# Skip products of a two-layer graph attention kernel, issued tile by tile in the middle of each layer

## What was changed

The skip products leave the tail. Each of the 25 tiles gets a product of its own in slots between the scans of blocks 3, 4, 5 and 6 (from slot 116 to slot 260, every fifth slot, beginning ten slots behind a block's end), in a part of PSUM bank 7, which the scans use too. A product waits for the read of the one before, and for the end of the scan before it. In layer one ScalarE copies each product, in the slot after, over the tile's columns of `xT`, which nothing else in the layer reads any more; in layer two VectorE adds it to the tile of `x_rows`. The next scan's first transpose into that bank waits for the reads.

```diff
--- before.py
+++ after.py
@@ -52,7 +52,7 @@
 ENDS = 97
 LATE_TILE, MASK_TILE = 10, 12
 PE_AHEAD = 1
-SKIP_SLOT, SKIP_EVERY = 5, 3
+SKIP_BLOCK, SKIP_AFTER, SKIP_EVERY = 3, 1, 5
 T_AHEAD = 2
 LATE_ENDS, LATE_ROWS, LATE_DST, LATE_MASKS = 1, 1, 6, 7
 LATE_BIAS_2, LATE_SKIP = 3, 5
@@ -74,6 +74,8 @@
 assert RING > SPAN + max(SIZES) + S_SLOTS + 1 and CHUNKS < 4 * RING
 assert LATE_ROWS + 2 * (ROW_SETS - 1) < LATE_DST and LATE_MASKS + T_AHEAD + 2 <= MASK_TILE
 assert LATE_MASKS + 2 + BINS <= SIZES[0] + S_SLOTS
+SKIP_AT = tuple(STARTS[j] + o for j in range(SKIP_BLOCK, NBLK) for o in range(S_SLOTS + SKIP_AFTER, SIZES[j] - 2, SKIP_EVERY))[0:BINS]
+assert len(SKIP_AT) == BINS
 
 
 def group(g):
@@ -157,8 +159,7 @@
         bias_rows = tmp([G * F])[0:BP + BR]
         bias_top = tmp([G * F], bf16)[0:BP + BR]
 
-        tmp = lender(table_f[:, 0:MASK_TILE, :].rearrange("p t c -> p (t c)"))
-        skip = tmp([BINS, F])
+        skip = xT[:, :].rearrange("p (t f) -> p t f", f=F)
         tmp = lender(table_f[:, MASK_TILE:BINS, :].rearrange("p t c -> p (t c)"))
         h_out = [tmp([G, F]) for _ in range(2)]
 
@@ -245,6 +246,7 @@
         bank_h1 = ps[:, 2, :]
         bank_p = [ps[:, 3, :], ps[:, 4, :]]
         bank_b = ps[:, 5, :]
+        bank_k = ps[:, 7, 0:P]
         bank_w = ps[:, 7, :]
 
 
@@ -323,10 +325,9 @@
                 yield (t if t < STEPS else None), ((j, t - STARTS[j + 1]) if j is not None else None), range(c, c + n)
                 t, c = t + 1, c + n
 
-        def skip_group(t, late):
-
-            g, rest = divmod(t - STEPS - SKIP_SLOT - late, SKIP_EVERY)
-            return g if rest == 0 and 0 <= g < NGR else None
+        def skip_tile(a, late):
+
+            return SKIP_AT.index(a - late) if a is not None and a - late in SKIP_AT else None
 
 
         by_dve = [False] * STEPS
@@ -592,6 +593,10 @@
                         if l == 0 and k == 0:
                             act.wait_ge(S["masks_ready"], 1)
                         nc.scalar.copy(acc[:, k, :], zeros[:, :]).then_inc(S["acc_clear"], 1)
+                    k = skip_tile(a, 1)
+                    if l == 0 and k is not None:
+                        act.wait_ge(S["skip_mm"], k + 1)
+                        nc.scalar.copy(skip[:, k, :], bank_k).then_inc(S["skip_read"], 1)
                     if s is not None:
                         scan(l, *s)
                     for c in cs:
@@ -734,19 +739,17 @@
                 nc.tensor.matmul(bank_u[n % NB][:, 0:CW], ones_b[:, :], bias3[:, l, :],
                                  start=False, stop=True).then_inc(S["t_mm"], 1)
 
-            def make_skip(l, g):
-
-                t0, k, _ = group(g)
-                pe.wait_ge(S["alpha_ready"], (l + 1) * STEPS)
-                if l == 0 and g == 0:
+            def make_skip(l, k):
+
+                n = l * BINS + k
+                if n == 0:
                     pe.wait_ge(S["wskip_ready"], 1)
                     pe.wait_ge(S["weights_in"], 16 * N_WEIGHT_DMA)
-                if g >= 2:
-                    pe.wait_ge(S["skip_read"], l * NGR + g - 1)
-                for t in range(k):
-                    last = nc.tensor.matmul(bank_x[g % 2][:, t * P:(t + 1) * P], xT[:, (t0 + t) * P:(t0 + t + 1) * P],
-                                            wskip[:, l, :], start=True, stop=True)
-                last.then_inc(S["skip_mm"], 1)
+                else:
+                    pe.wait_ge(S["skip_read"], n)
+                pe.wait_ge(S["scan_step"], (l * NBLK + BLOCK_OF[SKIP_AT[k]]) * SCAN_LINKS)
+                nc.tensor.matmul(bank_k, xT[:, k * P:(k + 1) * P], wskip[:, l, :], start=True, stop=True
+                                 ).then_inc(S["skip_mm"], 1)
 
             def step_t(l, t, b, count):
 
@@ -783,6 +786,8 @@
                     last.then_inc(S["row_tp"], 1)
                 if piece == 2:
                     pe.wait_ge(S["m_end_ready"], s + 1)
+                    if l > 0 or STARTS[j + 1] > SKIP_AT[0]:
+                        pe.wait_ge(S["skip_read"], l * BINS + sum(a < STARTS[j + 1] for a in SKIP_AT))
                     for n in range(2):
                         last = nc.tensor.transpose(bank_r[0:2, n * 64:n * 64 + r], m_end[0:r, 2 * n:2 * n + 2],
                                                    ident[0:r, 0:r])
@@ -836,15 +841,15 @@
                         if c % RB == RB - LOAD_AHEAD and c + LOAD_AHEAD < STEPS:
                             slot_next = slots_of(PE, c + LOAD_AHEAD)
                         step_u(l, c, slot[c % RB])
-                    if skip_group(t, 0) is not None:
-                        make_skip(l, skip_group(t, 0))
+                    if skip_tile(a, 0) is not None:
+                        make_skip(l, skip_tile(a, 0))
 
                 for g in range(NGR + 2):
                     if g < NGR:
                         t0, k, w = group(g)
                         m = l * NGR + g
                         if g == 0:
-                            pe.wait_ge(S["skip_read"], (l + 1) * NGR)
+                            pe.wait_ge(S["alpha_ready"], (l + 1) * STEPS)
                         pe.wait_ge(S["un_ready"], m + 1)
                         if g >= 1:
                             pe.wait_ge(S["uT0_ready"], m)
@@ -1075,16 +1080,10 @@
                 V.tensor_scalar(apart[:, c % UN, :], ncol_b[:, :], ndl_e[:, c:c + 1], None,
                                 ALU.not_equal).then_inc(S["apart_dve"], 1)
 
-            def read_skip(l, g):
-
-                t0, k, w = group(g)
-                dve.wait_ge(S["skip_mm"], l * NGR + g + 1)
-                product = bank_x[g % 2][:, 0:w].rearrange("p (t f) -> p t f", t=k)
-                if l == 0:
-                    V.tensor_copy(skip[:, t0:t0 + k, :], product).then_inc(S["skip_read"], 1)
-                else:
-                    rows = x_rows[:, t0:t0 + k, :]
-                    V.tensor_tensor(rows, rows, product, ALU.add).then_inc(S["skip_read"], 1)
+            def add_skip(k):
+
+                dve.wait_ge(S["skip_mm"], BINS + k + 1)
+                V.tensor_tensor(x_rows[:, k, :], x_rows[:, k, :], bank_k, ALU.add).then_inc(S["skip_read"], 1)
 
             def step_add(l, c, b):
                 n = l * STEPS + c
@@ -1198,11 +1197,11 @@
                             b_next = bins_of(DVE, c + LOAD_AHEAD)
                         if c in STARTS:
                             rescale(l, BLOCK_OF[c], b[c % RB])
-                    if skip_group(t, 1) is not None:
-                        read_skip(l, skip_group(t, 1))
+                    if l == 1 and skip_tile(a, 1) is not None:
+                        add_skip(skip_tile(a, 1))
                 step_add(l, STEPS - 1, b[RB - 1])
                 dve.wait_ge(S["u_added"], (l + 1) * STEPS)
-                dve.wait_ge(S["skip_read"], (l + 1) * NGR)
+                dve.wait_ge(S["skip_read"], (l + 1) * BINS)
 
 
                 def normalise(g):
```

## What the kernel has to compute

```python
def _transformer_conv(x, src, dst, qw, qb, kw, kb, vw, vb, sw, sb):
    ...
    alpha = jnp.einsum('ehd,ehd->eh', q[dst], k[src]) * scale
    m = jax.ops.segment_max(alpha, dst, num_segments=N)
    ex = jnp.exp(alpha - m[dst])
    denom = jax.ops.segment_sum(ex, dst, num_segments=N)
    w = ex / (denom[dst] + 1e-16)
    agg = jax.ops.segment_sum(w[:, :, None] * v[src], dst, num_segments=N)
    return agg.mean(axis=1) + x @ sw + sb
h = _transformer_conv(x, src, dst, q1_w, ..., s1_b)
h = h + x @ lin1_w + lin1_b
out = _transformer_conv(h, src, dst, q2_w, ..., s2_b)
out = out + h @ lin2_w + lin2_b
...
x = _layernorm(x + _L0_gnn_ref(...), axis=-1)
```

## Where the time went without the edit

| | before |
|---|---|
| time, median of 3 (range) | 1175.32 us (1173.75 to 1179.2) |
| profiled execution: time, span | 1174.93 us, 1173.1 us |
| busy: TensorE, VectorE | 955.5 us (81%), 991.3 us (84%) |
| busy: ScalarE, GpSimd | 796.3 us (68%), 755.3 us (64%) |
| busy 525 to 563 us (layer one's tail): TensorE, VectorE, ScalarE | 33.8, 34.1, 28.3 us |
| busy 1120 to 1157 us (layer two's tail and most of its node stage): the same | 31.9, 30.9, 23.1 us |

### Profiler output for the unedited kernel

The page is one execution under the profiler, slowest core; times in us unless marked ns, Lnnn a source line. Parts: engine busy times, 40 slices in busy tenths (PEclk is TensorE's granted clock), DMA queues, the critical chain, the costliest instruction groups (busy, mean ns, idle before and its releaser), DMA issues.

```text
span 1173.1 us, 33669 instructions
## 1 busy us (share of the span) xinstructions
PE 955.5 (81%) x6752; PEld 772.7 (66%) x6752; DVE 991.3 (84%) x5284; ACT 796.3 (68%) x2607; POOL 755.3 (64%) x801
## 2 busy tenths in 40 slices
PE   5777878798889888889886787879788888788886
PEld 4446667676767677678853565667676767676676
DVE  6798888888989888989778687878788988899986
ACT  4356567686868777787354465667776868787766
POOL 7777777777777777720067777777777777777000
PEclk9788899998999898999897889898989999999998
DMA  5223223232333233210033232223233333332001
GB/s 163 61 80 89 76 79 88 80 91 72 89 81 91 76 85 80 74 45 1 28 86 81 80 86 76 81 81 81 80 82 81 90 82 81 80 83 72 4 1 56
DMA packets 51520, 87.14 MB, mean 74 GB/s; under 512 B 16269, under 2 KB 24739, under 8 KB 51331
## 3 DMA queue, kind: packets, MB, share of 16 engines
q0 software_dynamic: 25024, 51.30, 17.3%
q10 hardware_dynamic: 17216, 27.80, 8.4%
q1 hardware_dynamic: 9091, 5.89, 1.7%
HBM read 81.58 MB, written 3.34 MB: 72 GB/s over the span
## 4 chain that ended last, share of the span: by engine, by line
PE 28%; DVE 28%; issue 17%; DMA 10%; POOL 9%; ACT 4%; DVEq 3%; ACTq 1%; POOLq 0%; SPq 0%
PE ps L772 14%; DVE junk L1064 11%; PE ps L760 9%; POOL gathered L449 9%; DVE acc L1095 7%; DMA gathered<-h_rows,src_e 6%; ACT whot L572 2%; DMA gathered<-in_x,src_e 2%; DVEq L1064 1%; DVE apart L1075 1%; PE ps L872 1%; DVEq L1095 1%; DVE hot_t L1055 1%; DVE max_b L1133 1%; DMA bk<-in_L_gnn_k_b 1%
## 5 line engine op out<-in xcount | busy, mean ns | idle before, releaser
L572 ACT ACTIVATE whot<-apart,below 128x128 f32<-128x128 bf16 x1664 | 553.7, 388 | 98.9 <-DVE apart L1075 68.6
L772 PE MATMUL ps<-gathered,whot 128*128 x3328 | 559.4, 295 | 75.0 <-ACT whot L572 51.1
L772 PEld LDWEIGHTS ps<-gathered,whot 128*128 128x128 f32 x3328 | 455.1, 199 | 141.7 <-issue 111.2
L760 PE MATMUL ps<-table,hot_t 128*128 x2496 | 443.3, 289 | 91.0 <-SPq L395 35.7
L1064 DVE SCALAR_TENSOR_TENSOR junk<-ps,gathered 128x129 f32<-128x129 f32 x1664 | 413.2, 286 | 92.2 <-PE ps L760 53.9
L449 POOL DMA_INDIRECT gathered<-in_x,src_e x391 | 378.5, 968 | 125.0 <-issue 73.4
L449 POOL DMA_INDIRECT gathered<-h_rows,src_e x391 | 373.0, 954 | 119.1 <-issue 79.5
L1095 DVE TENSOR_TENSOR acc<-ps,acc 128x258 f32 x832 | 351.6, 423 | 38.8 <-PE ps L772 26.2
L760 PEld LDWEIGHTS ps<-table,hot_t 128*128 128x128 bf16 x2496 | 252.6, 101 | 173.4 <-issue 133.6
L556 ACT ACTIVATE apart<-col_b,ndl_e 128x128 bf16<-128x128 bf16 x618 | 239.2, 387 | 0.0
L1064 DVE DVE_READ_ACCUMULATOR junk<-ps,gathered 128x1 f32 x1664 | 136.0, 82 | 0.0
(11 more groups left out here) (187 smaller groups left out, 552.9 us busy)
## 6 DMA issues: line engine op xcount, KB each, us to landing
dl_bc<-local_dst_rows ACTq DMA_DIRECT2D x102, 256.0 KB
gathered<-in_x,src_e POOLq DMA_INDIRECT x391
gathered<-h_rows,src_e POOLq DMA_INDIRECT x391
h_rows<-table SPq DMA_DIRECT2D x6, 256.0 KB, 2.3
out<-x_rows SPq DMA_DIRECT2D x6, 256.0 KB
dl_bc<-local_dst_rows SPq DMA_DIRECT2D x2, 256.0 KB
table<-in_L_gnn_q_w ACTq DMA_DIRECT2D x2, 128.0 KB, 3.2
table<-in_L_gnn_k_w ACTq DMA_DIRECT2D x2, 128.0 KB, 4.2
```

The costliest lines, as they stand in the source:

```text
L572: last = nc.scalar.activation(whot[:, c % UN, h, :], apart[:, c % UN, :], ACT.Exp, scale=FAR, bias=below[:, j % 2, h, o:o + 1])
L760: last = nc.tensor.matmul(bank_t[n % NB][:, 0:CW], hot_t[:, n // BC % 2, t % BC, :], table[:, bass.ds(b, 1), part, :].rearrange("p o c -> ...
L772: last = nc.tensor.matmul(bank_u[n % NB][:, h * C1:(h + 1) * C1], whot[:, c % UN, h, :], gathered[:, bass.ds(slot, 1), :].rearrange("p o c ...
```

## Expected

Closely matched TensorE, VectorE and ScalarE were taken to set the tails' end, GpSimd's gathers to pace the middle. Saving 8 us in the tails less 3 us in the middle made it 5 us faster: 1170 us, range 1161 to 1180.

## Timing with the edit

Run time went up by 2.9%.

The change made the kernel slower: 1210.65 us (median of 9 runs) against 1177.47 us for the kernel before (10 runs), a ratio of 1.0286 with a 95% interval of 1.0266 to 1.0306, or 33 us. The profiled execution of the changed kernel took 1214.78 us (span 1213.0 us).

The account below looks back on a forecast made before the run.

Parts of the forecast that it names:

- That GpSimd's gathers pace the middle of a layer: Middle of both layers: delays ahead of late gather landings mostly vanish in existing waits, leaving 3 us cost for both layers.
- What the sum counted: Middle, 25 products a layer: at most about 0.4 us of TensorE and 0.3 us of reading each, 10 us and more.
- That ScalarE's read might cost it its lead: Layer one's middle: copies wait for TensorE, 0.8 us a tile, half absorbed, plus 4 us layer two; 1182 us; slower 0.17.
- That taking the products out of the two tails: Both layers' tails: without seven skip groups each, 4.1 us saved in layer one, the same in layer two, 8 us in all.
- The saving of 0.58 us for a group: Layer one's tail: three slots take 3.28 us with a skip group, 2.7 us without; seven groups give 4.1 us.

## Review

### Why the prediction was wrong

The forecast was 1170 us, 5 us faster; the kernel took 1210.65 us, 33 us slower than the 1177.47 us of before. The main cause is one wait. In layer one ScalarE reads each skip product in the slot (turn of the loop) right behind the one in which TensorE makes it. ScalarE otherwise works some steps ahead of TensorE, making the weights that TensorE needs next; at each read it has to stop until TensorE has caught up, 55.2 us in all for 25 reads. With VectorE doing the reads and only this wait left on ScalarE the kernel took 1207.27 us (1202.1 to 1212.69 us in four runs), and without the wait 1178.11 us: the wait alone makes a difference of 29.2 us, most of the 33. With ScalarE's read put four slots behind the product instead of one, everything else kept, the kernel took 1174.97 us.

**That GpSimd's gathers pace the middle of a layer, so that delays there mostly vanish in waits for them, 3 us for both layers: the step that failed.** The number held in layer two, where VectorE reads the products: the three scoring blocks that hold 24 of them took 171.7 us after 171.5 us. That it was waits for gathers that took up the work there is not shown. In layer one the same blocks took 196.4 us instead of 160.7 us. What the sum counted was work, at most 0.4 us of TensorE and some 0.3 us of reading for a tile, and that much was right (0.39 us and 0.265 us in the trace). What it left out is where the reader stands in time. VectorE consumes what TensorE has just made, so the product is there when VectorE comes to it, and its 25 additions in layer two show no wait for the product. ScalarE is a producer for TensorE, and a read of TensorE's newest result turns it for that slot into a consumer.

The gathers did not hide this. The forecast rested on one landing late in each layer's chain of waits. In the three blocks of layer one that chain, in the kernel before, is mostly work of TensorE and VectorE; the gathers' transfers have 11.1% of it and GpSimd's issues 1.4% (169.85 to 330.57 us, share of each engine and line):

```profile
by line: DVE junk L1064 17.0%; PE ps L772 16.7%; issue 16.2%; PE ps L760 13.0%; DMA gathered<-in_x,src_e 11.1%; DVE acc L1095 10.0%; ACT whot L572 3.0%; DVEq L1064 2.0%; POOL gathered L449 1.4%; DVE hot_t L1055 1.4%; DVE max_b L1133 1.3%; D
```

Nor do the gathers go on unhindered: GpSimd may reuse a slot of its ring of gathered rows only after TensorE's weighted sum of it, and its waits for those sums in the three blocks went from 16.4 to 32.6 us. Still the gathers fell back less than the rest. The last gather of layer one started 19.5 us later, the layer's last scan 36.2 us later, and the blocks from the sixth to the last scan took 197.2 us after 195.3 us: a larger lead of the gathers gave nothing back.

**That ScalarE's read might cost it its lead: the rival that came true, too small.** It was named as the way to the slow side, with 0.8 us for each tile, half of it absorbed, and 1182 us (its terms add up to 1181 us). Measured were 2.2 us of wait and 1.5 us of lost time for each tile (52.7 and 35.7 us in the three blocks with 24 tiles), so about a third was absorbed. TensorE's own wait for weights there grew from 10.7 to 27.4 us, 0.7 us for a tile and close to the 0.8 us, but it is one link of the delay only. The cost was sized as one step's weights; it should have been sized by ScalarE's lead. The program caps that lead at four steps, as ScalarE has four buffers for weights and must wait for TensorE's sum before it uses one again. Counted in the traces of the three blocks (ends of the exponentials against ends of the sums), weights were ready on average 2.1 steps ahead of TensorE's sums in the kernel before, 1.0 steps in the changed one and 2.0 steps with the read four slots behind. At one, two and four slots of distance ScalarE waited 55.2, 30.8 and 5.9 us in all.

The Trainium skill, in PSUM — Partial Sum Buffer, section Engine vs sequencer instructions, says that ScalarE's queue is strict first in, first out. The trace agrees: after 2.89 us of waiting for the copy, the exponentials behind it started with no further wait, so they had been ready and stood behind it.

The Trainium skill, in Perfetto Trace Analysis, section Optimizing Scalar/DVE Operations, says that moving work to ScalarE may make sense when VectorE is saturated. Here busy shares were no guide to that: with the copies in the slot behind the product on ScalarE, 68% busy before, the three blocks of layer one took 35.7 us longer, and with the same copies on VectorE, 84% busy before, 3.9 us longer (164.6 after 160.7 us).

**That taking the products out of the two tails (the slots behind the last scored step) would give 8 us: right in kind, too large.** They gave 2.9 and 2.2 us in the changed kernel's trace, and 2.9 us each with the read four slots behind. The saving of 0.58 us for a group of up to four products was read from five of a tail's seven groups in a row, which makes 2.9 us; the other two were added at the same price. The first group had cost nothing visible: from the last scan's reduction to ScalarE's copy of its result took 8.7 us in layer one both with the group in it and without.

So even with the wait taken away the change is worth nothing that could be measured here: with the read four slots behind, the kernel took 0.9991 times as long as before (0.9975 to 1.0007). Its trace gains 5.8 us in the tails, and its last scans come later, measured from each layer's first one, by 2.3 us in layer one and 2.7 us in layer two. In layer one this lies in the three blocks with products (162.9 after 160.7 us). In layer two those blocks took no longer (171.1 after 171.5 us), and 2.4 us lie between the first and the third scan, ahead of any product there; their cause was not tested.

One part of the traces stays out of this account. In the profiled execution of the changed kernel the last three scoring blocks of layer two, which hold no product, took 148.8 us instead of 140.5 us, at a mean granted TensorE clock of 0.91 instead of 0.99. It makes the difference of the two spans (39.9 us) larger than that of the medians (33 us). With the read four slots behind, the same blocks took 141.6 us at 0.96. Whether the lower clock follows from the change was not tested.

### What to carry to other kernels

Before an engine is given a read, ask whether it runs ahead of or behind the engine that makes the data, and by how many slots: a leader that must wait for its follower's newest result gives up its lead, and the lost time goes by that lead and not by the length of the read. Here a read of 0.265 us cost 2.2 us of wait and 1.5 us of lost time. The number of buffers between the two engines, four here, says how far the lead can go. Give such a read to an engine that follows anyway, or place it later by as many slots as the leader is ahead. And before counting on a slower transfer to hide a delay, look how much of the chain of waits it makes in the very blocks that get the delay (here 12.5% with its issues), and whether its own buffers are freed by the delayed engine.

### What the runs showed of the hardware

The last three scoring blocks of layer two hold no product, and in all six profiled kernels TensorE has the same 899 recorded matmuls in them. From the kernel before and the changed one (window: us, TensorE's matmuls, weight loads, VectorE, ScalarE, GpSimd, each with its busy us, then granted clock, DMA share, GB/s):

```profile
959.52:1100.03 140.51, 116.15 (x899) 96.87 (x898) 124.45 (x698) 111.14 (x376) 95.49 (x100) 0.99 0.28 72
```

```profile
993.21:1142.03 148.82, 126.40 (x899) 104.84 (x899) 125.99 (x699) 111.56 (x378) 95.67 (x100) 0.91 0.26 68
```

The other four took 141.6 us (ScalarE's read four slots behind), 142.0 us (VectorE's read without the wait) and 143.1 us (ScalarE's read two slots behind) at a mean clock of 0.96, and 145.9 us (VectorE's read, ScalarE waiting) at 0.94. The time goes with the clock, and TensorE's busy time grows from 116.2 to 126.4 us for the same matmuls. A mean of 0.91 lies between the clock's two levels, 2.4 and 1.2 GHz: it makes about 27 of the 148.8 us at the lower one. So clock and time of this late stretch differ together by about 8 us between profiled executions, as much as the gain that was expected of both tails. Each is one execution of a different kernel, and what brings the clock down is not shown.
